# Chunk 0's operands made from the lookups by 0/1 matmuls instead of through DRAM, in a CIN and MLP kernel on eight cores

### Which function is being tuned?

```python
e = stack([tbl_f[ids[:, f]] for f in range(39)], axis=1)        # (2048, 39, 16)
x0 = xk = e
for idx, (W, b) in enumerate(((w0, b0), (w1, b1), (w2, b2))):    # W: (39, fk, 128), fk = 39, 64, 64
    z = relu(einsum('bhd,bkd,hks->bsd', x0, xk, W) + b[None, :, None])
    if idx != 2:
        xk = z[:, :64, :]
        direct.append(z[:, 64:, :])
    else:
        direct.append(z)
logit = sum(concatenate(direct, axis=1), axis=-1)                # (2048, 256)
h = maximum(concatenate([logit, dense_ctx], axis=1) @ W_top1 + b_top1, 0)
y = maximum(h @ W_top2 + b_top2, 0) @ W_top3
```

### Which lines change?

- The ids are loaded alone; w0's two transfers move to SyncE's queue, behind the first ids. The weights of layers 1 and 2 follow there in four transfers, once chunk 0's five lookups have landed.
- Chunk 0 isn't stored. VectorE places each lookup in a block of its own columns, TensorE collects the five by 0/1 matmuls, x0 is split into an fp32r part and the rest, and 0/1 matmuls spread the two (added up in the product) over the partitions: once for x0, seven times for the pair tiles (read from PSUM by VectorE), twenty times for xh (ten fills of two tiles, copied to SBUF by ScalarE: three ahead of layer 0's ReLU, seven behind it).
- The high and low parts of the weights are made for layer 1 first, for layer 2 behind the products of layer 1 of chunk 0.
- GpSimd looks up three chunks ahead in place of four (chunk 3 between the first subtractions, and each later one a period later). The top weights are loaded at chunk 9. Three buffers of the MLP now lie in `pair0`. The 16 warming matmuls on the weights become 3 before each of the five collecting ones, on the 0/1 tiles.

```diff
...
-GATHER_FIRST = 4
-WARM = 16
+GATHER_FIRST = 3
+WARM = 3
+TOP_AT = 9
...
+        x0_two = sb("x0_two", [PAIRED, W], F32R)
...
+        placed = xh[:, PARTS]
+        picks = low[0:PAIRED].rearrange("p s t w -> p (s t w)")
+        pick_xh, pick_pair = picks[:, 0:TK * P], picks[:, TK * P:TK * P + (T0 + 1) * ROWS0]
         w0_swapped = prod[:, PRODS - 1].rearrange("p t w -> p (t w)")[:, 0:T0 * S].rearrange("p (t s) -> p t s", s=S)
...
+        fill_ps = [b[:, 0:2 * W] for b in (x0_ps, z1, xk1, z2[0], z2[1], xk2[0], xk2[1])]
+        FILL_BANK = [0, 1, 2, 3, 4, 5, 6, 0, 3, 4]
+        FIRST_FILLS = 3
...
         def _(sp):
             for i, some in enumerate((slice(0, LOOKUPS), slice(LOOKUPS, N_LOOKUPS))):
                 sp.dma_start(ids_sb[:, :, some], ids[:, :, some]).then_inc(s_ids[i], 16)
+            sp.wait_ge(s_ids[0], 16)
+            sp.dma_start(w0_sb[0:ROWS0], w0_fwd).then_inc(s_w0, 16)
+            sp.dma_start(w0_swapped[0:ROWS0], w0_swp).then_inc(s_w0, 16)
+            for n in range(LOOKUPS):
+                sp.wait_ge(s_gather0[n], 16)
+            for i in range(PIECES):
+                sp.dma_start(stage[i], w12[:, piece(i), :]).then_inc(s_stage[i], 16)
+                sp.dma_start(w_whole[:, i * WHOLES:(i + 1) * WHOLES, :],
+                             w12[:, 2 * SPLITS + i * WHOLES:2 * SPLITS + (i + 1) * WHOLES, :]
+                             ).then_inc(s_whole[i], 16)
             def store_x0(c):
...
-            for c in range(AHEAD):
+            store_x0(1)
+            for c in range(1, AHEAD):
                 load_pair0(c)
                 store_x0(c + 1)
+                sp.wait_ge(s_x0col, 1)
...
                     sp.wait_ge(s_wlow, PIECES)
                 for part in range(PARTS):
                     load_xh(c, part)
-            sp.dma_start(wt1_sb[:], wt1[0:2 * P, :].rearrange("(k p) m -> p k m", p=P)).then_inc(s_top, 16)
-            sp.dma_start(wt1d_sb[:], wt1[2 * P:2 * P + D, :]).then_inc(s_top, 16)
-            sp.dma_start(wt2_sb[:], wt2.rearrange("(k p) m -> p k m", p=P)).then_inc(s_top, 16)
             for c in range(3, CHUNKS):
                 load_pair0(c)
...
+                if c == TOP_AT:
...
                                         bass.IndirectOffsetOnAxis(ap=rows_sb[:, at:at + 1], axis=0)
-                                        ).then_inc(s_gather[at // LOOKUPS], 16)
+                                        ).then_inc(s_gather[at // LOOKUPS] if at >= LOOKUPS else s_gather0[at], 16)
+            pool.memset(ident[:], 0.0).then_inc(s_ident, 1)
+            pool.wait_ge(s_ident, 1)
+            pool.affine_select(ident[:], ident[:], [[-1, P]], ALU.not_equal, 1.0, base=0, channel_multiplier=1
...
+                    pool.wait_ge(s_fillps, FILLS)
...
         @block.scalar
         def _(act):
-            act.dma_start(w0_sb[0:ROWS0], w0_fwd).then_inc(s_w0, 16)
-            act.dma_start(w0_swapped[0:ROWS0], w0_swp).then_inc(s_w0, 16)
-            act.wait_ge(s_x0[0], 16 * 3)
-            for i in range(PIECES):
-                act.dma_start(stage[i], w12[:, piece(i), :]).then_inc(s_stage[i], 16)
             act.dma_start(small_sb[:], small).then_inc(s_small, 16)
             act.dma_start(dense_t[:], dense_t_in).then_inc(s_small, 16)
-            act.dma_start(w_whole[:], w12[:, 2 * SPLITS:2 * TK, :]).then_inc(s_whole, 16)
-            for i in range(PIECES):
...
+            def fill(i):
+                act.wait_ge(s_fillps, i + 1)
+                act.activation(xh[:, 0:PARTS].rearrange("p s t w -> p (s t w)")[:, 2 * i * W:2 * (i + 1) * W],
+                               fill_ps[FILL_BANK[i]], ACT.Copy).then_inc(s_fill, 1)
+            def split_weights(i):
                 act.wait_ge(s_stage[i], 16)
                 act.activation(w_high[:, piece(i), :], stage[i], ACT.Copy).then_inc(s_whigh, 1)
+            act.wait_ge(s_x0col, 1)
+            act.activation(x0_two[:], z1[0:PAIRED, 0:W], ACT.Copy).then_inc(s_x0high, 1)
+            act.wait_ge(s_spread, 1)
+            act.activation(x0_three[0:ROWS0, 0, :], x0_ps[0:ROWS0, 0:W], ACT.Copy).then_inc(s_three0, 1)
+            for i in range(FIRST_FILLS):
+                fill(i)
+            split_weights(0)
...
+                act.wait_ge(s_prod, last_of(0, c - 1) + 1)
+                if c == 1:
+                    act.wait_ge(s_fill, FILLS)
                 act.activation(x0_ps[0:ROWS0, 0:W], x0_three[0:ROWS0, c % 2, :], ACT.Copy).then_inc(s_x0ps, 1)
             def activate0(c):
...
+                if c == 0:
+                    act.wait_ge(s_fill, FIRST_FILLS)
+                else:
                     act.wait_ge(s_prod, last_of(1, c - 1) + 1)
...
                         act.wait_ge(s_low, s - HIGHS + 1)
                     act.activation(high_sub(s), prod_sub(s), ACT.Copy).then_inc(s_high, 1)
                 for c in range(CHUNKS):
-                    if c and n == first_of(0, c) - 3:
+                    if c and n == first_of(0, c) - (3 if c > 1 else 1):
                         copy_x0(c)
                     if n == min(last_of(0, c) + LAG, first_of(1, c) - 1):
                         activate0(c)
+                        if c == 0:
+                            for i in range(FIRST_FILLS, FILLS):
+                                fill(i)
+                    if c == 0 and n == last_of(1, 0):
+                        split_weights(1)
                     if n == min(last_of(1, c) + LAG + 2, first_of(2, c) - 1):
                         activate1(c)
...
+            def place(n):
+                rows = P if n < LOOKUPS - 1 else RW * lookups(0)[-1][1]
+                dve.wait_ge(s_gather0[n], 16)
+                dve.tensor_tensor(placed[0:rows, n, :].rearrange("p (b d) -> p b d", d=D),
+                                  emb[0:rows, n, :].unsqueeze(1).broadcast_to([rows, RW, D]),
+                                  own_row[0:rows].unsqueeze(2).broadcast_to([rows, RW, D]), ALU.mult
+                                  ).then_inc(s_placed, 1)
+            def low_weights(i):
+                dve.wait_ge(s_whigh, i + 1)
+                dve.tensor_tensor(w_low[:, piece(i), :], stage[i], w_high[:, piece(i), :].bitcast(F32),
+                                  ALU.subtract).then_inc(s_wlow, 1)
+                dve.wait_ge(s_whole[i], 16)
+                dve.memset(w_whole[HALF:P, (i + 1) * WHOLES - 1, :], 0.0).then_inc(s_wzero, 1)
+            dve.memset(sel_sb[:], 0.0).then_inc(s_selzero, 1)
+            dve.wait_ge(s_selzero, 1)
+            dve.wait_ge(s_ident, 2)
...
+            for n in range(LOOKUPS - 1):
+                place(n)
             dve.wait_ge(s_w0, 32)
             dve.memset(w0_swapped[0:FIELDS, 0, :], 0.0).then_inc(s_w0zero, 1)
             dve.wait_ge(s_w0zero, 1)
             dve.tensor_tensor(w0_sb[0:ROWS0], w0_sb[0:ROWS0], w0_swapped[0:ROWS0], ALU.add).then_inc(s_w0sum, 1)
-            for i in range(PIECES):
-                dve.wait_ge(s_whigh, i + 1)
-                dve.tensor_tensor(w_low[:, piece(i), :], stage[i], w_high[:, piece(i), :].bitcast(F32),
-                                  ALU.subtract).then_inc(s_wlow, 1)
-            dve.wait_ge(s_whole, 16)
-            for layer in (1, 2):
-                dve.memset(w_whole[HALF:P, layer * WHOLES - 1, :], 0.0).then_inc(s_wzero, 1)
+            place(LOOKUPS - 1)
+            dve.wait_ge(s_x0high, 1)
+            dve.tensor_tensor(x0_two[HALF:PAIRED], z1[HALF:PAIRED, 0:W], x0_two[HALF:PAIRED].bitcast(F32),
+                              ALU.subtract).then_inc(s_x0low, 1)
...
-                    dve.wait_ge(s_x0ps, g.chunk + 1)
+                if g.layer == 0 and g.chunk == 0:
+                    dve.wait_ge(s_spread, 2 + g.part)
+                    dve.wait_ge(s_three0, 1)
+                    tiles = PARTS0[g.part]
+                    rows, one = ROWS0, first_pairs[:, tiles[0]:tiles[0] + many, :]
+                    other = x0_three[0:ROWS0, 0, :]
+                elif g.layer == 0:
...
             for n in range(len(GROUPS)):
                 multiply(n)
+                if n == last_of(0, 0):
+                    low_weights(0)
+                if n == last_of(1, 0):
+                    low_weights(1)
...
                     pe.matmul(h1_ps[m], wt1d_sb[:, m * P:(m + 1) * P], dense_t[:], start=True, stop=False)
-            pe.wait_ge(s_x0[0], 16 * 3)
-            pe.wait_ge(s_whigh, 1)
-            for _ in range(WARM):
-                pe.matmul(z1[:], w_high[:, 0, :], w_high[:, 0:4, :], start=True, stop=True)
+            def spread(dst, picked):
+                return pe.matmul(dst, picked, x0_two[:], start=True, stop=True)
+            def fill(i):
+                for at in range(2):
+                    t = 2 * i + at
+                    mm = spread(fill_ps[FILL_BANK[i]][:, at * W:(at + 1) * W], pick_xh[:, t * P:(t + 1) * P])
+                mm.then_inc(s_fillps, 1)
+            pe.wait_ge(s_pick, 2)
+            pe.wait_ge(s_sel, SEL_PARTS)
+            for n in range(LOOKUPS):
```

(162 more changed lines are left out.)

### What did one profiled run look like?

The page is one execution under the profiler, slowest core; times in us unless marked ns, Lnnn a source line. Parts: engine busy times, 40 slices in busy tenths (PEclk is TensorE's granted clock), DMA queues, the critical chain, the costliest instruction groups (busy, mean ns, idle before and its releaser), DMA issues.

```text
span 368.9 us, 5454 instructions; the slowest of 8 cores (364.8 to 368.9 us)
## 1 busy us (share of the span) xinstructions
PE 323.0 (88%) x1884; PEld 293.7 (80%) x1884; DVE 231.5 (63%) x198; ACT 154.8 (42%) x266; POOL 276.5 (75%) x214
## 2 busy tenths in 40 slices
PE   0006478599999999999999999999999999999997
PEld 0005357499999999999999999999999999999985
DVE  1002263676777868686868686868686886868510
ACT  0021051427272727272727272727272636354313
POOL 2776046756989898989898989898989693939630
PEclk9999579699999999999999999999999999999999
DMA  3169999999999998989799989998989899800000
GB/s 100 13 172 238 231 210 229 234 230 227 229 216 232 209 215 165 226 166 225 144 225 197 220 154 226 189 234 166 223 171 227 169 223 205 189 1 2 1 2 0
DMA packets 36962, 63.99 MB, mean 173 GB/s; under 512 B 22299, under 2 KB 25980, under 8 KB 36806
## 3 DMA queue, kind: packets, MB, share of 16 engines
q1 hardware_dynamic: 33506, 59.49, 73.4%
q10 hardware_dynamic: 868, 3.48, 3.5%
q0 software_dynamic: 2560, 0.66, 3.0%
HBM read 62.58 MB, written 1.03 MB: 172 GB/s over the span
## 4 chain that ended last, share of the span: by engine, by line
PE 81%; DMA 11%; POOL 3%; issue 3%; SPq 1%; ACT 0%; DVE 0%; DVEq 0%
PE z L523 18%; PE z L513 11%; PE z L530 10%; PE z_odd L523 9%; PE z_even L523 9%; PE z_even L530 5%; PE z_odd L530 5%; PE z L542 5%; DMA xh<-x_rows 4%; DMA x_rows<-emb 3%; PE z_even L542 3%; PE z_odd L542 2%; POOL emb L329 2%; DMA emb<-in_table_dram,rows_sb 2%; DMA ids_sb<-in_ids_dram 2%
## 5 line engine op out<-in xcount | busy, mean ns | idle before, releaser
L346 POOL TENSOR_TENSOR low<-prod,high 128x768 fp32r<-128x768 f32 (+1 forms) x128 | 197.0, 1559 | 55.7 <-ACT high L415 54.8
L415 ACT ACTIVATE high<-prod 128x768 fp32r<-128x768 f32 (+1 forms) x128 | 91.2, 734 | 90.8 <-DVE prod L474 90.3
L474 DVE TENSOR_TENSOR prod<-xh,xk 128x1280 f32<-128x1280 f32 x64 | 92.0, 1482 | 35.4 <-ACT xk L368 30.2
L523 PE MATMUL z<-prod,w_whole 128*128 128x256 f32 x320 | 82.6, 390 | 8.4 <-ACT direct L368 5.8
L329 POOL DMA_INDIRECT emb<-in_table_dram,rows_sb x80 | 77.8, 972 | 15.4 <-issue 12.3
L523 PEld LDWEIGHTS z<-prod,w_whole 128*128 128x128 f32 x320 | 57.8, 196 | 14.6 <-ACT direct L368 6.0
L513 PE MATMUL z<-prod,w_sb 117*128 117x256 f32 (+1 forms) x224 | 55.8, 391 | 8.2 <-DVE prod L474 8.2
L474 DVE TENSOR_TENSOR prod<-xh,xk_odd 128x1280 f32<-128x1280 f32 x32 | 46.3, 1484 | 14.7 <-POOL low L346 7.4
L530 PE MATMUL z<-high,w_high 128*128 128x256 f32 x160 | 54.1, 363 | 0.0
L474 DVE TENSOR_TENSOR prod<-xh,xk_even 128x1280 f32<-128x1280 f32 x32 | 46.5, 1485 | 10.6 <-POOL low L346 7.4
L513 PEld LDWEIGHTS z<-prod,w_sb 117*128 117x128 f32 (+1 forms) x224 | 41.9, 197 | 13.6 <-issue 8.6
(11 more groups left out here) (63 smaller groups left out, 332.9 us busy)
## 6 DMA issues: line engine op xcount, KB each, us to landing
xh<-x_rows SPq DMA_DIRECT2D x128, 320.0 KB, 10.0
pair<-x_rows SPq DMA_DIRECT2D x48, 273.0 KB
x_three<-x_rows SPq DMA_DIRECT2D x48, 39.0 KB
emb<-in_table_dram,rows_sb POOLq DMA_INDIRECT x80, 7.8
xh<-in_w_dram ACTq DMA_DIRECT2D x2, 640.0 KB, 8.3
w_whole<-in_w_dram ACTq DMA_DIRECT2D x1, 1280.0 KB, 17.9
wt_sb<-in_W_top_dram SPq DMA_DIRECT2D x2, 512.0 KB, 14.2
x_rows<-emb SPq DMA_DIRECT2D x16, 32.0 KB, 2.9
```

The costliest lines, as they stand in the source:

```text
L346: pool.tensor_tensor(low_sub(s), prod_sub(s), high_sub(s).bitcast(F32), ALU.subtract).then_inc(s_low, 1)
L415: act.activation(high_sub(s), prod_sub(s), ACT.Copy).then_inc(s_high, 1)
L474: dve.tensor_tensor(prod_tiles(n), one, other.unsqueeze(1).broadcast_to([rows, many, W]), ALU.mult).then_inc(s_prod, 1)
L523: pe.matmul(acc, w_whole[:, whole_at(g.layer, g.part) + at, :], prod_tiles(n)[:, SPLIT[g.part] + at, :], start=first, stop=False)
```

### How long did it take before?

| what | value |
|---|---|
| median of three runs | 371.67 us (371.13 to 375.89) |
| profiled execution: its time, span of its slowest core | 370.71 us, 368.9 us |
| spans of the eight cores | 364.8 to 368.9 us |
| PE busy | 323.0 us (88%) |
| GpSimd, VectorE, ScalarE busy | 276.5 (75%), 231.5 (63%), 154.8 us (42%) |
| all DMA | 63.99 MB, mean 173 GB/s |
| xh from DRAM | 128 transfers of 320 KB |
| pair tiles from DRAM | 48 transfers of 273 KB |
| x0_three from DRAM | 48 transfers of 39 KB |
| weights of layers 1 and 2 | 2 transfers of 640 KB, 1 of 1280 KB |

### Faster or slower?

New time over old: 1.0795, so slower.

| what | before | after |
|---|---|---|
| median of four runs | 373.78 us (371.13 to 376.26) | 403.94 us (402.43 to 408.37) |
| ratio, 95% interval | | 1.0795 (1.0669 to 1.0921) |
| profiled execution: its time, span of its slowest core | 370.71, 368.9 us | 403.07, 401.3 us |
| spans of the eight cores | 364.8 to 368.9 us | 388.0 to 401.3 us |
| PE busy | 323.0 us (88%) | 344.6 us (86%) |

A forecast was written before the change was run, and what follows sets the result against it. Chunk 0's DRAM trip, then transfers, bound the start; TensorE binds from 80 us. Compute (20 + 31.7, less waits, plus fills) and transfers both put chunk 2's layer 0 at 52 to 53 us, 20 earlier: 371.7 - 20 = 352 us (343 to 362).

The forecast's parts named there:

- The start is worth 20 us: Start through layer 0 of chunk 2: skipping chunk 0's DRAM trip starts that layer at 52 to 53 us, not 72.57.
- All behind moves along: 371.7 - 20 = 352: Everything after layer 0 of chunk 2: it shifts earlier by the 20 us won, giving 352 us.
- Layer 0 of chunk 2 is the last group to wait long for a transfer: Before the change, transfers bind the start up to this layer, at 72.57 us; from 80 us on TensorE binds.
- The strongest way to the other side: Later chunks' stores wait for lookups one period later; TensorE waits some 2 us in 13 periods: 378 us; slower 0.04.
- TensorE is at the full clock and fills 80 to 330 us: From 80 to 330 us: TensorE is busy all 250 us at granted clock 1.00, work the change does not touch.

### Why was the prediction wrong?

The prediction was 352 us (343 to 362), with 0.88 for faster; the time is 403.94 us.

The main cause of the slowdown is that lookups are made three chunks ahead instead of four. With that one number put back, the changed kernel took 360.6 us in place of 403.9; with that one number changed, the kernel before took 414.7 us in place of 371.2. Nothing else in the diff is needed for the loss. The store of a chunk waits for its lookups, and all later loads of the same queue stand behind that store: with three more lookups made ahead of all else (18 in place of 15) the changed kernel took 374.0 us, and with the store put behind the loads of xh still 392 to 393.

A period, below, is the time from one chunk's layer 0 to the next one's.

Point by point:

- *The start is worth 20 us.* Right in mechanism and nearly in size. Layer 0 of chunk 2, forecast at 52 to 53 us from 72.6, starts at a median of 52.9 us over the cores, from 70.8: 18 us. The ids, estimated at 3 us when loaded alone, took 3.7 on core 6. The first products were forecast at 20 us and come at 18.6 to 21.3 us on seven cores, at 26.3 on the slowest.
- *"All behind moves along: 371.7 - 20 = 352."* This step failed. It took over the period of before, 18.3 us on core 5 from chunk 3 on, because the diff leaves the work of a period alone; but the diff moves each chunk's lookups a whole period later, and the period became 22.2 us. On that core 12 periods by 3.9 us are 47 us. The start pays back 20.5 (layer 0 of chunk 3 at 72.19 us, from 92.65), and the stretch behind layer 0 of chunk 15 is 5 us shorter (49 us, from 54), for a reason that was not looked into. That leaves 22 us, as its span grew: 388.0 - 366.4. About 3 of the 47 us fall to the one period with the top weights (25.3 us), a cost that vanishes with four chunks ahead.
- *Layer 0 of chunk 2 is the last group to wait long for a transfer.* Not quite: the same core's layer 0 of chunk 3 waits as long, 2.96 us against 3.01. The step did not decide anything, as TensorE is busy throughout from 80 us on.

```profile
94.39 2.08 DVE L474 TENSOR_TENSOR prod<-pair,x_ps 117x1024 f32<-117x1024 f32 x2 [2.96 <-DMA pair<-x_rows]
```

- *The strongest way to the other side: each store waits for lookups made one period later, 2 us of wait in each of 13 periods, 378 us.* That was the mechanism that came, sized at about half of what it cost (2 us per period against 3.9). At 378 us it would still have lain within 2% of the kernel before; no outcome above that had a price, and slower had a chance of 0.04. Its 2 us were not worked out from the circle, which is: a chunk's store, 22 us until the pair loads have landed that stand behind the store and eight xh loads in the same queue, 4 us to the first subtraction for layer 2, 14 us of subtractions and lookups back to back on GpSimd, and 4 us until the last lookup has landed and the store after the next can go: 44 us for two chunks, against two periods of 18.7 us, 37. The excess of 6.7 us is 3.4 per period. An estimate from the other side agrees: the DMA engines are busy some 17 us of a period (0.93 of 18.7 before, 0.79 of 22 after), which leaves 1 to 2 us on average in a period of 18.7; after the change they idle for 4 to 5.
- *TensorE is at the full clock and fills 80 to 330 us.* True only as long as it is fed: after the change it is busy 224 of 250 us at a mean granted clock of 0.97; with four chunks ahead it is 250 of 250 at 1.00 again.
- *Which lines of the trace before gave it away.* GpSimd's last lookup of chunk 6 and the store that needs it, on core 3, and the traffic from 118 to 140 us in 40 slices:

```profile
111.77 0.96 POOL L329 DMA_INDIRECT emb<-in_table_dram,rows_sb  x1 [0.16 <-issue]
```

```profile
119.59 1.40 SPq L272 DMA_DIRECT2D x_rows<-emb  x3
```

```profile
GB/s 184 244 212 173 129 195 194 194 240 212 190 172 178 207 230 145 215 228 298 215 251 242 233 255 216 261 233 220 272 223 207 227 212 179 184 166 168 202 203 187
```

The store goes 6.9 us after the lookup's issue ends. This cost nothing there, as the queue still held work: the DMA engines moved 210 GB/s, and in no slice of half a microsecond less than 129. The store is 8.8 us ahead of layer 0 of chunk 5 (128.37 us), less than half of the period by which the diff moves the lookups. After the change it is issued at 123.40 us, with layer 0 of chunk 5 at 123.21.

- With four chunks ahead the changed kernel (360.6 us) is still 8 us over the forecast of 352. Its cores 4 to 7 have spans of 347.6 to 350.4 us, cores 0 to 3 of 356.9 to 358.8. On cores 0 to 3 ScalarE stands still for some 10 to 14 us in all between 19 and 34 us, mostly with no releaser that the profile can name (the tags "issue" and "remote"), and layer 1 of chunk 0 follows late:

```profile
28.45 0.60 ACT L440 ACTIVATE xh<-x_ps 128x512 f32<-128x512 f32 x1 [8.06 <-issue]
33.55 0.60 ACT L440 ACTIVATE xh<-z 128x512 f32<-128x512 f32 x1 [4.50 <-issue]
```

(ScalarE's timeline, core 3, four chunks ahead.) In the five profiles with the new start such gaps occur on some or all of cores 0 to 3 and on none of cores 4 to 7. What they are was not tried and stays open.

### What carries over to other kernels?

When a diff lowers a lookahead, walk the circle once: from the late operation through its landing, through everything that stands behind its wait in the same queue's program, to whatever lets the next one be made. Compare that with the number of periods that the lookahead gives it (here 44 us with 37), and not with the latency of one operation. Where the circle spans two chunks, what one of its steps saves is shared by two periods. And in this kernel an idle stretch of the DMA engines beside an engine that waited for DMA meant that the transfers were asked for too late, not that they were slow.

### What did the runs show of the hardware?

- A store that waited for a lookup of 128 rows (an indirect DMA) went 4 us after the lookup's issue near the end of a burst of transfers and 6 to 8 us after it inside one (medians 3.9, 6.3 and 7.4 us with 15, 16 and 18 lookups ahead), so that of the 3.0 us by which a lookup came earlier in the burst, 2.4 were lost again in its landing.
- The store of one chunk (63 KB in three transfers) had landed 7 us after its issue behind 2.56 MB of xh loads in the same queue (median of its largest transfer 6.4 us), beside a median of 1.8 us for that transfer in the changed kernel, where it goes ahead of them.
- With the new start, ScalarE lost up to 13 us between 19 and 34 us with nothing in the profile that it waited for, on cores 0 to 3 alone; the longest single gap was 3.5 to 9.8 us in each of the five profiles.
